# Reordered preparation, and three small GpSimd writes between indirect transfers, in a two-layer mixture-of-experts kernel

## The edit

In the preparation, the third and fourth style products on TensorE move one and two sorting products ahead, and the bias products go behind the last sorting product; on VectorE the copies of the two bias tables go behind the sorting copies, with a join. On GpSimd a function `pause` writes a single element, waits for the write, and does so three times; it stands between the indirect transfers from the third of block 3 up to `store_out(14)`. Those of block 4 stay together, and `store_out(3)` now comes behind all four of them instead of behind the first.

```diff
@@ buffers
+        spare = sb("spare", [1, 1])
@@ gpsimd
+            def pause(n):
+                for _ in range(n):
+                    own.link(G_.memset(spare[:], 0.0))
...
             scatter(3, 0, 2)
             root2(10)
-            scatter(3, 2, 8)
+            for i in range(2, 8):
+                if i > 2:
+                    pause(3)
+                scatter(3, i, i + 1)
             root_time(4)
             store_out(1)
+            pause(3)
             store_out(2)
-            scatter(4, 0, 1)
-            store_out(3)
-            scatter(4, 1, 4)
-            for w in range(4, 33):
+            pause(3)
+            scatter(4, 0, 4)
+            for w in range(3, 15):
+                pause(3)
+                store_out(w)
+            for w in range(15, 33):
                 store_out(w)
             gather_y()
@@ vector
             load_start(dve, starts, 0)
-            dve.wait_ge(s["bias_mm"], 1)
-            own.mark(V.tensor_copy(bo_c[:], bank[5][:, FT * NWP:(FT + 1) * NWP]))
-            V.tensor_copy(bi_c[:], bank[5][:, 0:FT * NWP].rearrange("p (a n) -> p a n", a=FT)).then_inc(s["small_out"], 1)
             dve.wait_ge(s["style_mm"], 4)
             dve.wait_ge(s["style_bias"], 16)
...
             sort_x(3, 12, 2)
             sort_x(4, 14, 2)
+            dve.wait_ge(s["bias_mm"], 1)
+            own.mark(V.tensor_copy(bo_c[:], bank[5][:, FT * NWP:(FT + 1) * NWP]))
+            V.tensor_copy(bi_c[:], bank[5][:, 0:FT * NWP].rearrange("p (a n) -> p a n", a=FT)).then_inc(s["small_out"], 1)
+            own.join()
             load_start(dve, starts, 2)
@@ tensor
-            for t in range(1, 6):
+            for t in range(1, 5):
                 sort_x(t)
             pe.wait_ge(s["layer2_landed"], 2 * 16)
             style(2, sw1[:], hyp2_t[:], SH2)
+            sort_x(5)
             sort_x(6)
-            sort_x(7)
             pe.wait_ge(s["style_out"], 3)
             pe.wait_ge(s["style_end_landed"], 16)
             mm(bank[7][0:NU, 4 * NU:4 * NU + 2 * D], sty_t[:], sw2[:], start=True, stop=True).then_inc(s["style_mm"], 1)
+            for t in range(7, S // 2):
+                sort_x(t)
             pe.wait_ge(s["biases"], 2 * 16)
             for ft in range(FT):
                 mm(bank[5][:, ft * NWP:(ft + 1) * NWP], bi_r[:, ft * P:(ft + 1) * P], win_hot[:], start=True, stop=True)
             mm(bank[5][:, FT * NWP:(FT + 1) * NWP], bo_r[:], win_hot[:], start=True, stop=True).then_inc(s["bias_mm"], 1)
-            for t in range(8, S // 2):
-                sort_x(t)
```

## The computation

```python
# layer 0, expert_idx has one expert per sample
h = gelu(einsum('bsh,bhi->bsi', x, Wi[expert_idx]) + bi[expert_idx][:, None, :])
r = einsum('bsi,bih->bsh', h, Wo[expert_idx]) + bo[expert_idx][:, None, :] + x
x = layernorm(r, 1e-12) * gamma[expert_idx][:, None, :] + beta[expert_idx][:, None, :]
# layer 1
h = layernorm(x, 1e-5) * ln_g + ln_b
h = (h - h.mean(1)) * rsqrt(h.var(1) + 1e-8)            # over the steps of a sample
se = subj_emb[subject_ids]
hyp = relu(se @ hyp_w1 + hyp_b1) @ hyp_w2 + hyp_b2
sty = relu(hyp @ sty_w1 + sty_b1) @ sty_w2 + sty_b2
g, b = split(sty, 2); h = h * (softplus(g) + 1e-8)[:, None, :] + b[:, None, :]
gates, idx = top_k(softmax(h @ router_w), 2); gates /= gates.sum(-1)
y = sum over the two experts e of gates * (relu(h @ exp_w1[e] + exp_b1[e]) @ exp_w2[e] + exp_b2[e])
return x + y
```

## The kernel as it stood

| | before |
|---|---|
| median of 3 runs | 184.47 us (184.1 to 184.53) |
| profiled execution: time, span | 184.1 us, 182.3 us |
| TensorE busy | 156.5 us (86%) |
| VectorE busy | 127.6 us (70%) |
| ScalarE busy | 94.4 us (52%) |
| GpSimd busy | 112.2 us (62%), 168 instructions |
| `store_out` transfers (L604) | x39, 37.6 us busy, mean 963 ns |
| `scatter` transfers (L599) | x32, 32.4 us busy, mean 1012 ns |
| chain that ended last | PE 46%, DVE 26%, ACT 9%, issue 7%, DMA 6%, POOL 2% |

### Its profile

One profiled execution on the slowest core, in us unless ns is written; L12 is line 12 of the kernel. 1 busy time (PEld: TensorE's weight loads), 2 busy tenths in 40 slices (PEclk: granted clock), 3 DMA queues, 4 the chain that ended last, 5 costly groups with the idle time before them and its releaser, 6 DMA issues.

```text
span 182.3 us, 5237 instructions
## 1 busy us (share of the span) xinstructions
PE 156.5 (86%) x1298; PEld 149.5 (82%) x1298; DVE 127.6 (70%) x635; ACT 94.4 (52%) x311; POOL 112.2 (62%) x168
## 2 busy tenths in 40 slices
PE   6997999999999979598999999999979999993000
PEld 5776899999999979497999898999979999992000
DVE  5717859999999999979998886744345645554083
ACT  3116824586759438557368466665546565660000
POOL 8971013473887998878857862777777764666000
PEclk9999999999999999999999999999999999999655
DMA  3999942999941169355747687867888873171594
GB/s 67 279 275 331 396 160 75 210 303 360 336 155 44 35 180 282 105 175 169 220 102 207 184 225 221 208 152 252 252 264 243 259 227 96 34 262 45 155 390 162
DMA packets 33950, 36.90 MB, mean 202 GB/s; under 512 B 4104, under 2 KB 23376, under 8 KB 33792
## 3 DMA queue, kind: packets, MB, share of 16 engines
q1 hardware_dynamic: 30528, 30.04, 57.7%
q0 software_dynamic: 2912, 6.44, 10.4%
q10 hardware_dynamic: 480, 0.08, 0.2%
HBM read 28.83 MB, written 7.71 MB: 200 GB/s over the span
## 4 chain that ended last, share of the span: by engine, by line
PE 46%; DVE 26%; ACT 9%; issue 7%; DMA 6%; POOL 2%; DVEq 1%; SPq 1%; ACTq 1%; POOLq 0%
PE bank L1500 14%; PE bank L1515 13%; PE bank L1421 4%; PE bank L1403 3%; DVE st L808 3%; PE bank L1315 2%; PE bank L1301 2%; ACT hidden L1147 2%; DMA o_all<-o_rows 2%; DMA pairs<-pair_rows 2%; PE bank L1490 2%; ACT h_t L1161 2%; DVE shifted L830 2%; DVE mv L811 2%; DVE centred L867 2%
## 5 line engine op out<-in xcount | busy, mean ns | idle before, releaser
L1207 ACT ACTIVATE hidden<-bank,b_c 128x128 f32<-128x128 f32 x156 | 44.4, 368 | 29.0 <-PE bank L1500 27.7
L604 POOL DMA_INDIRECT o_rows<-weighted,dest x39 | 37.6, 963 | 16.2 <-DVE weighted L967 9.8
L1500 PE MATMUL bank<-h_t,win_w 128*128 128x128 f32 x312 | 41.7, 277 | 0.4 <-DVE h_t L945 0.4
L1515 PE MATMUL bank<-w_sb,hidden 128*128 x312 | 41.3, 277 | 0.5 <-issue 0.5
L599 POOL DMA_INDIRECT pair_rows<-rows,slot x32 | 32.4, 1012 | 15.0 <-issue 8.9
L1515 PEld LDWEIGHTS bank<-w_sb,hidden 128*128 128x128 f32 x312 | 37.8, 192 | 1.2 <-issue 1.0
L1500 PEld LDWEIGHTS bank<-h_t,win_w 128*128 128x128 f32 x312 | 37.9, 192 | 0.7 <-DVE h_t L945 0.6
L1147 ACT ACTIVATE hidden<-bank,bi_c 128x128 f32<-128x128 f32 x88 | 24.4, 374 | 10.8 <-PE bank L1403 10.8
L964 DVE TENSOR_TENSOR biased<-bank,b_all 128x128 f32<-128x128 f32 x39 | 11.3, 289 | 23.0 <-PE bank L1515 18.9
L1403 PE MATMUL bank<-x_t,win_w 128*128 (+1 forms) x176 | 23.0, 278 | 1.6 <-DVE x_t L736 1.2
L1421 PE MATMUL bank<-wo_sb,hidden 128*128 x176 | 23.2, 275 | 0.0
(11 more groups left out here) (228 smaller groups left out, 226.7 us busy)
## 6 DMA issues: line engine op xcount, KB each, us to landing
win_w<-in_L_cond_exp_w_dram SPq DMA_DIRECT2D x39, 256.0 KB
win_w<-in_L_cond_Wi_dram SPq DMA_DIRECT2D x22, 256.0 KB
pairs<-pair_rows SPq DMA_DIRECT2D x39, 65.0 KB
wo_sb<-in_L_cond_Wo_dram SPq DMA_DIRECT2D x8, 256.0 KB, 6.0
w_sb<-in_L_cond_exp_w_dram SPq DMA_DIRECT2D x8, 256.0 KB
o_all<-o_rows SPq DMA_DIRECT2D x4, 512.0 KB, 5.4
y_rows<-y SPq DMA_DIRECT2D x11, 128.0 KB
o_all<-in_x_dram SPq DMA_DIRECT2D x4, 256.0 KB, 4.9
```

The source lines that it names most:

```text
L604: pool.indirect_dma_start(o_rows, bass.IndirectOffsetOnAxis(dest[:, w:w + 1], 0), weighted[:, w % OUTS, :], None).then_inc(o_stored[w % OU ...
L1207: A.activation(hidden[:, w % 3, ft * P:(ft + 1) * P], bank[w % 2][:, ft * P:(ft + 1) * P], ACT.Relu, bias=b1_flat[:, bass.ds(bias, FT)][:, ...
L1500: last = mm(bank[w % 2][:, ft * P:(ft + 1) * P], win_w[:, (NW + w) % RING, ft * P:(ft + 1) * P], h_t[:, w % 3, :], start=True, stop=True)
L1515: last = mm(bank[3 + w % 2][:, 0:D], hidden[:, w % 3, ft * P:(ft + 1) * P], w2_sb[:, bass.ds(expert, FF)][:, ft * D:(ft + 1) * D], start=( ...
```

## A guess before measuring

From about 100 us to the last product the waits were almost all TensorE, GpSimd's transfers running behind, then a fixed tail. Start -1.2, pauses before the root +2.0, end +1.4 gave +2.2 us: 186.1 us, range 183.0 to 188.2 us.

## Measured

The kernel now needs 2.7% more time.

The changed kernel takes 190.32 us in the median of 12 runs, the kernel before 184.99 us in the median of 12; the ratio is 1.027, 95% interval 1.0231 to 1.0309. It is slower.

A forecast was written before the change was run, and what follows sets the result against it.

The forecast's parts named there:

- The mechanism on GpSimd: GpSimd's queue of indirect transfers: it no longer catches up, adding 1.4 us, and five pauses delay the fifth block's root.
- the other side: Pauses cost only 0.3 us each, or spacing transfers speeds loads and VectorE: kernel takes 183.2 us; chance of faster 0.30.
- the price of a pause in front of an output: GpSimd's three single-element writes: about 0.5 us on the gap of 0.30 us, so a step of 1.26 us becomes 1.76 us.
- predicted way from block 4's slots to the last transfer: GpSimd's steps from the fifth block's slots to the last output: 56.5 us against 55.1 us, adding 1.4 us.
- the start: Preparation: ScalarE's style functions begin near 13.9 us instead of 15.17 us, first Gelu 1.2 us sooner; a gain of 1.2 us.
- the five pauses before the root: GpSimd before the fifth block's root: 2.5 us of pauses, about 0.5 us of slack, entered as +2.0 us.
- the tail: The stretch behind the last TensorE product, taken as fixed, with no term in the sum.

## Review

### Why the prediction had the side right and the size wrong

The forecast was 186.1 us, 183.0 to 188.2 us, with 2.2 us added to the kernel before. The changed kernel took 190.32 us in the median; the ratio came out at 1.027, and the span of the profiled execution grew by 5.9 us.

**Main cause.** The pauses among GpSimd's output transfers made each of twelve steps 1.97 us long where it had been 1.26 us. TensorE makes a window every 1.9 us, and GpSimd was already behind when the steps began; afterwards it could only work off its queue at 1.26 us per transfer until the end. The last transfer started 4.4 us after its data was ready, where before it had started 0.3 us after, and everything that follows (the load back and the sums) shifted with it. With the pauses among the outputs taken out and the rest of the change left in, the kernel took 185.75 us in place of 189.94 us; with the preparation of before and all the pauses in, it took 189.14 us.

**The mechanism on GpSimd was right.** The prediction said that GpSimd would no longer catch up before the end, that five pauses would push back a root that VectorE needs at once, and it gave a gain from spacing the transfers as the other side only. All of it holds in the profile. The spacing brought nothing: the transfers kept their lengths, and the way from block 4's slots to the last weighted window took 54.7 us where it had taken 54.8 us. The root started 0.25 us after its data before, and at the moment GpSimd became free after; VectorE then waited 0.94 us for it.

**The step that failed first: the price of a pause in front of an output.** It was put at 0.5 us on top of the old gap, everywhere. Three chained writes of one element take 0.38 us. In front of a scatter they and the gap cost 0.36 us more than the old gap of 0.30 us (a step of 1.62 us for 1.26 us); in front of an output 0.71 us more, because the gap behind the writes is 0.63 us there and not 0.28 us. The difference is a second wait behind the wait for a write. An output waits for its weighted window, which stood in front of the transfer alone before and there was part of the 0.30 us; behind a pause the wait for the last write stands there as well. Moving the window's wait ahead of the writes, all else equal, cut the step to 1.63 us and the kernel to 185.9 us. The predicted way from block 4's slots to the last transfer was 56.5 us, the measured one 59.2 us: three steps of 1.26, twelve of 1.97 and 25 of 1.27 us. This term was 2.7 us short.

**The second step that failed: the start.** It was put at a gain of 1.2 us, from ScalarE's chain of style functions alone. That chain did start sooner, by 0.7 us, but the first Gelu came 0.74 us later, since TensorE ran the sorting products at 0.23 us per instruction where they had taken 0.13 us, and the products up for the first window, which had not been the last to arrive, then were. This term was 1.9 us off. The same preparation with GpSimd's old queue came out at a ratio of 1.0007 (0.9959 to 1.0056) to the kernel before, which leaves no room for a gain of 1.2 us. It leaves room for a loss of up to 1 us, and two other comparisons point that way: in an earlier set it took 185.64, 186.17 and 188.38 us beside 183.76 and 184.45 us, and with all the pauses in, the new preparation took 0.8 us more than the old one. With VectorE's part of it alone and TensorE's order left as it was, the sorting products kept the fast pace, the first Gelu came 0.55 us sooner and the ratio was 0.9928 (0.987 to 0.9986). Even there the expected 1.2 us did not come whole: the products up wait for VectorE's sorting copies.

**The third: the five pauses before the root**, put at 2.0 us on the slots. They cost 1.8 us on GpSimd, and the slots moved by 1.94 us in all, of which 0.78 us was there already when block 3's scatters began. So the pauses gave 1.2 us, and this term was 0.8 us too large, most of it because a pause in front of a scatter cost 0.36 us and not 0.5 us. The sum of the three corrections, 1.9 + 2.7 - 0.8 = 3.8 us, less the 0.1 us that the tail was shorter, is what lies between the +2.2 us predicted and the 5.9 us of the spans.

**What stays open.** Why the pace doubled at 11 to 12.5 us with the old order of TensorE's products (three executions), and with the new one between 16 and 17 us (four executions) or only near 25 us (a fifth), was not settled. The granted clock in the profile says nothing of it; it is 1.00, the level of 2.4 GHz, in both kernels. Two stretches of the changed kernel, in the view by stretches (columns: from and to, length, TensorE's busy time and instructions, granted clock, share of the DMA engines, GB/s):

```profile
12.00:14.00 2.00, 2.00 (x7) 1.00 1.15 315
14.00:17.00 3.00, 3.00 (x16) 1.00 1.17 315
```

and the same of the kernel before:

```profile
12.00:14.00 2.00, 2.00 (x13) 1.00 1.17 304
14.00:17.00 3.00, 2.41 (x20) 1.00 1.17 321
```

The engine counts as fully busy in both from 12 to 14 us, with 7 instructions in one and 13 in the other. The Trainium skill, in "TensorE: Matmul & The Clock Gate", Part 1: The HAM clock gate, says that the array by default runs at half of its 2.4 GHz and that activity releases the full clock, that how much of the start is slow varies between runs of one kernel, and that the recorded clock events can't be fully trusted. The instructions' length here, 0.23 and 0.13 us, would go with its two levels; that the order of the products moves the moment is what the eight executions suggest, and no run isolated the reason.

### What to carry to other kernels

A stall put into an in-order queue costs nothing only as long as that queue catches up with its producer before the last item: count the steps from the point where it is behind to the end, old and new, and not the sum of the stalls. Price a synchronising instruction by what it does to the gap behind it, not by its own length, and where a transfer stands behind a wait for a write, put its other waits ahead of the write. And a chain that is shortened at the start pays only up to the next engine in it; where that engine has two paces, see in the timeline at which one its instructions run.

### What the runs showed of the hardware that was not expected

- A GpSimd indirect transfer started 0.30 us after another one, with or without a wait for its data; 0.28 us after a chained write when only that write was waited for; and 0.62 to 0.63 us after it when a second semaphore was waited for too. Two semaphores waited for behind another transfer left the gap at 0.30 us.
- Three chained writes of one element took 0.38 us on GpSimd, less than the 0.49 us that a step of 0.19 us, from a write of 32x32 near the start to the instruction chained to it, would give (2 x 0.19 + 0.11 us).
- The same TensorE instructions ran at 0.23 and at 0.13 us in stretches that both show a granted clock of 1.00. In one execution of the changed preparation with GpSimd's old queue they were still at the slow pace at 24 us, and the first Gelu came at 21.67 us; in another of the same program it came at 19.47 us.
